# One layer of an early-fusion model on one core: three groups of normalised rows written by ScalarE instead of VectorE

## What was changed

The input group that is normed inside the scan stage (`input_norm(2)`) and the router's rows of chunks 0 and 1 are written by ScalarE, as scale * x + shift with shift = -mean * rstd; VectorE computes the shift for the four batches in one operation. ScalarE's copies of the transposed router rows move from step 11 to step 12 of its order. The groups outside the scan stage stay on VectorE.

```diff
 # ScalarE
+            def normalise(norm, dst, src, t):
+                return nc.scalar.activation(dst, src, ACT.Identity, bias=shift[:, norm, t:t + 1],
+                                            scale=rstd[:, norm, t:t + 1])
+            def input_norm(n):
+                j = JS[n]
+                act.wait_ge(shift_rdy, 1)
+                for b in range(NB):
+                    ins = normalise(0, xn[:, j, b, :], h_tok[:, j, b, :], NB * j + b)
+                ins.then_inc(xn_ready, 1)
+            def router_rows(j):
+                act.wait_ge(shift_rdy, j + 2)
+                for b in range(NB):
+                    ins = normalise(2, xf[:, NB * j + b, :], h_tok[:, j, b, :], NB * j + b)
+                ins.then_inc(xf_rdy, 1)
...
                     elif s == 5:
+                        input_norm(2)
                         transposed(2)
...
                     elif s == 11:
+                        router_rows(n - 1)
+                    elif s == 12:
                         router_input(n - 1)
 # VectorE
+            def inverse_and_shift(norm, j):
+                inverse()
+                t = slice(NB * j, NB * j + NB)
+                v.scalar_tensor_tensor(shift[:, norm, t], mv[:, norm, t, 0], -1.0, rstd[:, norm, t],
+                                       ALU.mult, ALU.mult).then_inc(shift_rdy, 1)
...
                     elif s == 4:
-                        input_norm(2)
+                        inverse_and_shift(0, JS[2])
...
                     elif s == 10:
-                        router_rows(n - 1)
+                        inverse_and_shift(2, n - 1)
```

More of the change, by code:

```diff
@@ L167, in build @@
         rstd = sb("rstd", [P, 3, NT])
+        shift = sb("shift", [P, 3, NT])
         gate = sb("gate", [P, TOPK, NT])
@@ L307, in build @@
         rstd_rdy = sem("rstd_rdy")
+        shift_rdy = sem("shift_rdy")
         xn_ready = sem("xn_ready")
```

## The computation

```python
def _layernorm(x, eps=1e-05):
    m, v = mean(x, -1), var(x, -1)
    return (x - m) / sqrt(v + eps)

def step(h, ins):                       # the scan, over 384 tokens
    dA_t, dBu_t, C_t = ins
    h = dA_t * h + dBu_t
    return (h, einsum('bdn,bn->bd', h, C_t))

h = concatenate([tokens_of_the_images, txt], axis=1)
h = h + attn(_layernorm(h))             # norm 0 is the inner one; attn has a norm (1) of its own
h = h + ffn(_layernorm(h))              # norm 2: the router's rows; top 2 of 8 experts
```

## The kernel as it stood

| | |
|---|---|
| median time | 474.81 us |
| profiled execution, own time | 477.6 us |
| its span in the profile | 475.8 us |
| TensorE busy | 391.2 us (82%) |
| VectorE busy | 300.5 us (63%) |
| ScalarE busy | 193.2 us (41%) |
| GpSimd busy | 214.8 us (45%) |
| scan of a step on VectorE (L1471), 48 of them | 1778 ns each |
| product ahead of it (L1466), 48 of them | 946 ns each |
| product with C on GpSimd (L581), 48 of them | 1696 ns each |
| larger matmul of the state sums (L837), 96 of them | 705 ns each |
| normalising operation of VectorE in `xf` (L1367), 12 of them | 603 ns each |

### Its profile

The page is one execution under the profiler, slowest core; times in us unless marked ns, Lnnn a source line. Parts: engine busy times, 40 slices in busy tenths (PEclk is TensorE's granted clock), DMA queues, the critical chain, the costliest instruction groups (busy, mean ns, idle before and its releaser), DMA issues.

```text
span 475.8 us, 6805 instructions
## 1 busy us (share of the span) xinstructions
PE 391.2 (82%) x2329; PEld 292.6 (62%) x2329; DVE 300.5 (63%) x483; ACT 193.2 (41%) x455; POOL 214.8 (45%) x201
## 2 busy tenths in 40 slices
PE   5899878978856977879587895999999999999900
PEld 4467446544423543536254674799999999999900
DVE  5433258899999999999997647244344343443251
ACT  1564246556723365434542120044544435444400
POOL 6777720543635643656244005235454444543232
PEclk9999889789987996999789978699999999999965
DMA  6210003433433663777553640011111111111062
GB/s 180 55 9 5 7 0 104 89 82 96 112 90 108 185 163 112 209 180 196 137 147 92 288 144 0 23 52 43 57 47 50 52 45 58 47 50 49 25 215 91
DMA packets 31862, 43.94 MB, mean 92 GB/s; under 512 B 8285, under 2 KB 21438, under 8 KB 31326
## 3 DMA queue, kind: packets, MB, share of 16 engines
q1 hardware_dynamic: 27486, 35.94, 26.8%
q0 software_dynamic: 4352, 7.71, 6.3%
HBM read 37.73 MB, written 5.90 MB: 92 GB/s over the span
## 4 chain that ended last, share of the span: by engine, by line
PE 45%; issue 17%; DVE 17%; POOL 12%; ACT 4%; DMA 3%; SPq 0%; DVEq 0%; POOLq 0%; ACTq 0%
PE ps L1011 14%; POOL w_all L581 9%; PE ps L994 9%; PE ps L1000 6%; DVE w_all L1471 6%; DVE ps L1466 3%; PE ps L778 3%; DVE y_cm L1401 2%; PE ps L971 2%; PE ps L984 1%; POOL h_tok L617 1%; DVE y_cm L1397 1%; PE ps L837 1%; DMA w_all<-y_dram 1%; DMA y_dram<-u_cm,tok_out 1%
## 5 line engine op out<-in xcount | busy, mean ns | idle before, releaser
L581 POOL TENSOR_TENSOR w_all<-w_all 128x768 f32<-128x768 f32 x48 | 81.4, 1696 | 29.8 <-DVE w_all L1471 25.8
L1471 DVE TENSOR_TENSOR_SCAN w_all<-decay,ps 128x780 f32<-128x780 f32 x48 | 85.4, 1778 | 1.6
L610 POOL DMA_INDIRECT y_dram<-u_cm,tok_out x31 | 34.9, 1127 | 73.4 <-ACT u_cm L1313 71.2
L837 PE MATMUL ps<-w_all,cst 128*128 128x512 f32 x96 | 59.5, 705 | 7.3 <-POOL w_all L581 7.0
L552 POOL DMA_INDIRECT w_all<-in_pix,gidx x42 | 43.2, 1028 | 14.9 <-issue 12.5
L778 PE MATMUL ps<-cst 128*128 128x256 f32 x160 | 44.4, 441 | 5.2 <-DMA cst<-in_cst 5.2
L1298 ACT ACTIVATE u_cm<-ps,x_cm 128x128 f32<-128x128 f32 x96 | 26.5, 377 | 54.5 <-PE ps L1000 54.5
L1466 DVE TENSOR_TENSOR ps<-dtu_cm,ps 128x768 f32<-128x768 f32 x48 | 45.4, 946 | 2.0 <-PE ps L821 1.7
L778 PEld LDWEIGHTS ps<-cst 128*128 128x128 f32 x160 | 35.2, 225 | 12.0 <-DMA cst<-in_cst 5.2
L576 POOL COPY carry<-w_all 128x6 f32<-128x6 f32 x32 | 6.7, 210 | 77.9 <-DVE w_all L1471 77.9
L1209 ACT ACTIVATE decay<-dt_cm,a_neg 128x512 f32<-128x512 f32 x48 | 34.2, 712 | 16.3 <-DVE dt_cm L1433 10.1
(11 more groups left out here) (218 smaller groups left out, 721.4 us busy)
## 6 DMA issues: line engine op xcount, KB each, us to landing
w_all<-c_dram SPq DMA_DIRECT2D x48, 256.0 KB, 3.4
w_all<-c_dram SPq DMA_DIRECT2D x96, 64.0 KB, 3.5
w_all<-in_w_all SPq DMA_DIRECT2D x16, 289.0 KB, 3.9
w_all<-in_w_all SPq DMA_DIRECT2D x4, 1156.0 KB, 7.0
w_all<-y_dram SPq DMA_DIRECT2D x3, 768.0 KB, 6.4
x_dram<-x_cm SPq DMA_DIRECT2D x3, 384.0 KB, 3.7
out<-h_tok SPq DMA_DIRECT2D x3, 384.0 KB, 2.6
w_all<-in_pix,gidx POOLq DMA_INDIRECT x42, 2.3
```

The source lines that it names most:

```text
L581: nc.gpsimd.tensor_tensor(segments(hcs[at % 2]), inner(states[at % 2]), segments(c_sb[at % RING]), ALU.mult).then_inc(hc_rdy, 1)
L610: pool.indirect_dma_start(y_dram, bass.IndirectOffsetOnAxis(ap=tok_out[:, i:i + 1].bitcast(U32), axis=0), y_out[:, i % 2, :], None).then_i ...
L837: nc.tensor.matmul(sums[:, 0:4 * P], ident, hcs[at % 2][:, 0:4 * P], start=False, stop=at % S == S - 1, skip_group_check=True)
L1471: v.tensor_tensor_scan(states[p], decay[:, at % RING, :], wide(p), 0.0, ALU.mult, ALU.add).then_inc(scanned, 1)
```

## Forecast, written ahead of the run

The scan stage, 48 steps paced by VectorE, was taken as the bound. Two router groups at +2.5 to +5.2 us and the input group at 0 gave +5 to +10, likeliest +7: 481.8 us, range 477.5 to 486.5.

## On the chip

The edit cost 3.8% of the run time.

The changed kernel takes 496.31 us (median; 493.71 to 499.59); the kernel before took 478.96 us beside it. The ratio is 1.0383, with a 95% interval of 1.0339 to 1.0426: slower by about 18 us. The ratios in this document compare undisturbed runs alone and so can differ a little from a ratio of two medians. Its profiled execution took 492.46 us, its span is 490.7 us.

The account below looks back on a forecast made before the run.

Parts of the forecast that it names:

- VectorE gives up about 2.4 us per group: Scan stage: normalising operations holding VectorE 2.62 us leave it, a small product joins; about 2.4 us leave in each of three groups.
- The input group comes out even, as VectorE waits for ScalarE's copy of x: Input group: VectorE already waits 0.26 us for that copy behind the same transposes, so its gain is absorbed: 0 us.
- The late rows eat VectorE's gain and no more: Router group, step 13: ScalarE's rows end near 190.6 us, the carry near 193.8; VectorE starts as before, its gain gone.
- The late copies delay step 14 by about 2.5 us: Router group: logits wait some 2.2 us for ScalarE's copies, ahead of the next B rows; step 14 about 2.5 us late.
- TensorE will probably get a lower clock: that adds 0 to 2.7 us per group.: Router groups: TensorE, idle twice, probably gets a lower clock, adding 0 to 2.7 us per group.
- The rest of the sum, two groups at +2.5 us: Low end of the forecast for each of two router groups, +2.5 us, with nothing added for a lower clock.
- The other side: TensorE and ScalarE have slack, all three blocks of 2.4 us come off: 467.6 us; faster by over 2% given 0.03.

## Review

### Why the prediction was wrong

The kernel became slower by 3.8% (496.3 us beside 479.0), where 481.8 us (+7) was forecast, with a range up to 486.5. The direction, TensorE's two waits and a lower clock behind them were forecast; what the clock costs was put far too low.

**The main cause.** The router's rows of two chunks are written inside the scan stage, in steps 11 to 15 of the next chunk; call each a router group. In each of them TensorE, whose queue is in order, now idles twice: about 3.1 us for the rows, which ScalarE writes only after the carry and the decays of its step, and 2.1 us for the copies of the transposed rows, which stand one step later behind another carry and two more decays. Behind the wait for the rows the granted clock is 0.50 (1.2 GHz) instead of 1.00, so transposes, state sums and the next B rows (TensorE's input to VectorE's next step) take twice their time. Behind the wait for the copies it is full for the first logits and falls to 0.50 in the state sums, some 2 us on. VectorE's next steps wait for the carries, which ScalarE puts into PSUM only after those B rows. From the first scan to the last (the chain) it is 190.4 us instead of 172.7. With idle matmuls in the two waits, and the rows and copies where the change had put them, 11.3 of these 17.8 us are gone, and the kernel takes 485.9 us instead of 496.3: the clock is about two thirds of the loss, the waits themselves one third.

**VectorE gives up about 2.4 us per group.** Right for the input group and the first router group (2.4 us each). In the second router group it was 1.0 us: the new operation that computes the shift, on 4 elements, took 1.68 us there and 0.17 us in the other two. In this group GpSimd's product with C had started 0.03 us ahead of it:

```profile
247.47 1.68 POOL L583 TENSOR_TENSOR w_all<-w_all 128x768 f32<-128x768 f32 x1 [0.99 <-DVE w_all L1501]
...
247.50 1.68 DVE L1393 SCALAR_TENSOR_TENSOR shift<-mv,rstd 128x4 f32<-128x4 f32 x1
```

The Trainium skill, "SBUF — State Buffer", section "SBUF: two separate sides", says that VectorE and GpSimd share one pair of ports as an exclusive lock, that a VectorE operation with two inputs in SBUF counts among those that need it against a GpSimd operation that reads SBUF, and that whichever starts first holds it. The trace agrees: 1.68 us against 0.17 for the same operation, by who came first. (In the other two groups GpSimd copies a carry first, so its product starts 0.1 us after the shift.) More than half of the 2.4 us was itself time that VectorE spent beside such a product: in the kernel before, one of the four normalising operations of each of these three groups took 1.73 to 1.77 us beside a product of GpSimd, the others 0.37; the four of the last chunk, with no product beside them, took 1.25 us in all.

**The input group comes out even, as VectorE waits for ScalarE's copy of x.** The outcome was right: with that group alone on ScalarE the kernel took 478.3 us beside 477.7. The wait named was the small one. VectorE was 2.4 us ahead, then lost 2.02 us to TensorE's B rows, which stand behind the transposes of the late rows, and only 0.48 us at the copy of x (0.74 instead of 0.26).

**The late rows eat VectorE's gain and no more.** The forecast had step 13 start as before (+0.1 us), apart from the clock; in the changed kernel it starts 3.3 us late. The four activations took 1.84 us instead of the estimated 1.5, and the rest is the clock: from the first transpose to the end of the B rows it took 5.66 us (187.90 to 193.56), against 2.84 us for the same work in the kernel before (188.53 to 191.72, less 0.35 in which it waited for a scan). With the late rows but the copies put back, the chain was 5.9 us over that of the kernel before.

**The late copies delay step 14 by about 2.5 us.** The place was right, and again the clock made the size. Moving the copies alone, with all rows left on VectorE, made the chain 11.0 us longer: 4.9 us in each group and 1.35 us once between them. TensorE was still at half clock when it came to the logits and sums of the next step, so step 15 lost 1.7 and 2.0 us too, which the forecast had left out. With three idle matmuls in that wait, the same late copies cost 3.7 us of the chain in all.

**"TensorE will probably get a lower clock: that adds 0 to 2.7 us per group."** This is the step that failed: the term of the clock was put too low. The likeliest sum, +7 us, held 1.0 us of it per group, and the range 2.7 at most; the 2.7 stood there without a working, and the row beside it (two state sums in 2.06 us, where the mean of one is 0.705) shows 0.65 us for two matmuls alone. In fact there was half clock behind each of the four waits, for transposes, sums and B rows, and behind the copies' wait on into the logits and sums of the next step. With the waits filled by idle matmuls 5.3 and 5.7 us came back in the two groups. The rest of the sum, two groups at +2.5 us, was nearly right: with the waits filled the groups cost 2.9 and 2.5 us, and the chain was 6.5 us over that of the kernel before, where the forecast without clock was 5.

The Trainium skill, "TensorE: Matmul & The Clock Gate", section "HAM oscillation — how this bites in real kernels", tells of a kernel where each wait for data sends the array back to half clock, so that this cost comes again with every wait. The trace agrees: 0.50 behind the waits for rows in both groups; 0.70 and 0.79 over some 4 us behind those for copies, and 0.50 again over the next stretch of the second.

**A last small part, not foreseen.** At step 4 of chunk 2 another 1.35 us is lost. No moved work stands there: ahead of that step's B rows TensorE had idled 2.17 us for a scan in either kernel; behind it the products of D and u (`skip_term`) ran at full clock before (the first two in 1.12 us) and mostly at half clock now (1.89 us). It shows too in the runs with late copies, with filled waits and with the rows put first (0.8 to 1.35 us), not in those with the input group alone or the copies put back. What shifts the clock there was not settled.

**The other side.** That TensorE and ScalarE had slack, and all three blocks of 2.4 us would come off (467.6 us), was given little chance and did not happen: with the operations as placed, VectorE waited 20.4 us in all for ScalarE's carries, where it had not waited for one before.

**Engine or order.** The loss is not the price of ScalarE for these rows. With its four activations put ahead of the carry and the decays, and the copies at their old step, the kernel took 478.2 us beside 477.7 (ratio 1.0018, 0.9982 to 1.0054). In this order nothing was won either: in the first group 2.0 us of VectorE's 2.4 were kept; a dip of the clock between the groups, the wait behind GpSimd and another dip in the second group took them back. Whether an order without these would win was not tried.

### What to carry to other kernels

Work that leaves the busiest engine still has consumers: see at what point of the new engine's queue the result comes out, and what stands behind the consumer in its own in-order queue. Where that consumer is TensorE, count a new wait of the length seen here (2.1 and 3.1 us) twice, once as the wait and once as the work behind it at half clock, which here reached into the next step. And when a producer is moved, try first where it stands in its queue: here the order, with the same engine and the same operations, was worth all of 18 us (496.3 us, or 478.2 beside 477.7).

### What the runs showed of the hardware

- Idle matmuls in a wait made the kernel faster: eight of them in each router group took it from 496.3 to 485.9 us, and the loss in the scan stage from 17.8 to 6.5 us.
- With late copies alone TensorE's clock was 1.00 ahead of a wait of 2.12 us and 0.50 behind it. With the rows put first it was full behind a wait of 1.82 us for four transposes (0.66 us) and halved for the next eight (1.12 us). Behind the waits that fillers had shortened, 0.83 and 0.96 us, it stayed full. The 2.17 us idle ahead of the step of `skip_term` left it full in the kernel before, and the same 2.17 us did not in the changed one: the length of a wait alone did not decide it.
- The clock changed out of step with the work. In the changed kernel's first router group the B rows ahead of the wait for the copies ran at half clock (0.42 us at 193.14, against 0.27 before); after 2.12 us of idling the logits ran at nearly full speed (0.61 us, 0.51 before), and the sums behind them slowly again.
- A VectorE operation on 4 elements took 0.17 us or 1.68 us, by whether GpSimd's product had just started.
